# Routed experts with the wholly filled tiles placed last, and the output copied ahead of them

### What does this kernel compute?

```python
x = L0_attn_x                                   # (4, 512, 256): N = 2048 tokens of D = 256
xn = layernorm(x)
out = x + attention(xn) + ffn(xn)

def ffn(x):                                     # 8 experts, 2 for each token
    topv, topi = top_k(softmax(x @ Wg + bg), 2)
    h = gelu(x @ W1[n] + b1[n])                 # 256 -> 512, for each expert n
    h = gelu(h @ W2[n] + b2[n])                 # 512 -> 512
    eo = h @ W3[n] + b3[n]                      # 512 -> 256
    return sum over the 2 chosen n of topv * eo
```

### Which lines change?

Tiles are of two kinds now. Those that an expert fills wholly stand at the end of the 39, expert by expert; the at most one partly filled tile of each expert stands at the front, and tiles that nobody uses lie between. At most 14 tiles come before the filled ones, so the first 16 adds hold all slots that name a spare row. Behind the 16th add SyncE copies `sums` to the output; the 17th add waits for that copy, and it and all later ones go to the output itself. To place the slots VectorE runs seven more small operations in the routing (RT_STEPS 29 to 36), three of them on 128x128 elements, and three more operations where it counts the expert of each tile. GpSimd has one more set-up memset and wait.

```diff
-        sums_of = [in_big(NE + 5) for _ in range(3)] + [sb("tiles_before", [P, NE + 5], F32)[:, :]]
-        ctile = sums_of[0][:, 5:NE + 5]
-        base = sums_of[3][:, 4:NE + 4]
+        sums_of = [in_big(2 * (NE + 5)).rearrange("p (c e) -> p c e", c=2) for _ in range(3)]
+        sums_of.append(sb("tiles_before", [P, 2, NE + 5], F32)[:, :, :])
+        fulls, others = [sums_of[0][:, c, 5:NE + 5] for c in range(2)]
+        fulls_before, others_before = [sums_of[3][:, c, 4:NE + 4] for c in range(2)]
...
+        IN_OUT = 16
+        assert NT + (2 * N - NE * (P - 1)) // -P <= IN_OUT
...
-            sp.wait_ge(added, 16 * NT)
+            sp.wait_ge(added, 16 * IN_OUT)
             sp.dma_start(out.rearrange("b (p t) d -> (b p) (t d)", p=P // B),
                          sums[0:N].rearrange("(p t) d -> p (t d)", p=P)).then_inc(out_saved, 16)
             sp.wait_ge(out_saved, 16)
+            sp.wait_ge(added, 16 * NT)
...
+            own.wait()
+            own.done(pool.memset(sums_of[0][:, 0, 4:5], -float(NT)))
             own.wait()
...
                 pool.wait_ge(y_biased, j + 1)
-                pool.indirect_dma_start(out=sums, out_offset=bass.IndirectOffsetOnAxis(
+                if j == IN_OUT:
+                    pool.wait_ge(out_saved, 16)
+                to = sums if j < IN_OUT else out.rearrange("b t d -> (b t) d")
+                pool.indirect_dma_start(out=to, out_offset=bass.IndirectOffsetOnAxis(
...
             do(dve.tensor_tensor(full, cnt.unsqueeze(2).to_broadcast([P, NE, TT]),
-                                 thr.unsqueeze(1).to_broadcast([P, NE, TT]), ALU.is_gt))
-            do(dve.tensor_reduce(ctile, full, X, ALU.add))
+                                 thr.unsqueeze(1).to_broadcast([P, NE, TT]), ALU.is_ge))
+            do(dve.tensor_reduce(fulls, full, X, ALU.add))
+            do(dve.tensor_scalar(full128, fulls, float(P), None, ALU.mult))
+            do(dve.tensor_tensor(others, cnt, full128, ALU.is_gt))
             max_parts(0, 0)
             remainder(10)
             for k in range(3):
                 at, by = slice(4, NE + 4), slice(4 - (1 << k), NE + 4 - (1 << k))
-                do(dve.tensor_tensor(sums_of[k + 1][:, at], sums_of[k][:, at], sums_of[k][:, by], ALU.add))
-            do(dve.tensor_scalar(base128, base, float(P), None, ALU.mult))
-            do(dve.tensor_tensor(pos, bank[7][:, 0:TT * NE].rearrange("p (t e) -> p t e", e=NE),
-                                 base128.unsqueeze(1).to_broadcast([P, TT, NE]), ALU.add))
+                do(dve.tensor_tensor(sums_of[k + 1][:, :, at], sums_of[k][:, :, at], sums_of[k][:, :, by], ALU.add))
+            ranks_in = bank[7][:, 0:TT * NE].rearrange("p (t e) -> p t e", e=NE)
...
+            do(dve.scalar_tensor_tensor(out=full_at, in0=fulls, scalar=-1.0, in1=fulls_before,
+                                        op0=ALU.mult, op1=ALU.subtract))
+            do(dve.scalar_tensor_tensor(out=other_by, in0=others_before, scalar=float(P), in1=full128,
+                                        op0=ALU.mult, op1=ALU.subtract))
+            do(dve.scalar_tensor_tensor(out=full_by, in0=full_at, scalar=float(P), in1=other_by,
+                                        op0=ALU.mult, op1=ALU.subtract))
+            do(dve.tensor_tensor(eq, ranks_in, over_t(full128), ALU.is_lt))
+            do(dve.tensor_tensor(pos, ranks_in, over_t(other_by), ALU.add))
+            do(dve.tensor_tensor(eq, eq, over_t(full_by), ALU.mult))
+            do(dve.tensor_tensor(pos, pos, eq, ALU.add))
             remainder(11)
...
-                e.then_wait(dve.tensor_tensor(past, tile_no[:, :].unsqueeze(2).to_broadcast([P, NT + 1, NE - 1]),
-                                              base[:, 1:NE].unsqueeze(1).to_broadcast([P, NT + 1, NE - 1]),
-                                              ALU.is_ge))
-                e.then_wait(dve.tensor_reduce(texp_f, past, X, ALU.add))
+                for first, count in ((others_before[:, 1:NE], texp_f), (full_at[:, 0:NE - 1], texp_g)):
+                    e.then_wait(dve.tensor_tensor(past, tile_no[:, :].unsqueeze(2).to_broadcast([P, NT + 1, NE - 1]),
+                                                  first.unsqueeze(1).to_broadcast([P, NT + 1, NE - 1]), ALU.is_ge))
+                    e.then_wait(dve.tensor_reduce(count, past, X, ALU.add))
+                e.then_wait(dve.tensor_tensor(texp_f, texp_f, texp_g, ALU.subtract))
                 dve.tensor_copy(texp[:, :], texp_f).then_inc(texp_ready, 1)
```

More of the change, by code:

```diff
@@ L156, in build @@
         sums_at = taken[0]
-        sums_of = [in_big(NE + 5) for _ in range(3)] + [sb("tiles_before", [P, NE + 5], F32)[:, :]]
-        ctile = sums_of[0][:, 5:NE + 5]
-        base = sums_of[3][:, 4:NE + 4]
-        base128 = in_big(NE)
+        sums_of = [in_big(2 * (NE + 5)).rearrange("p (c e) -> p c e", c=2) for _ in range(3)]
+        sums_of.append(sb("tiles_before", [P, 2, NE + 5], F32)[:, :, :])
+        fulls, others = [sums_of[0][:, c, 5:NE + 5] for c in range(2)]
+        fulls_before, others_before = [sums_of[3][:, c, 4:NE + 4] for c in range(2)]
+        full_at = sb("full_at", [P, NE], F32)[:, :]
+        full128 = in_big(NE)
+        other_by = in_big(NE)
+        full_by = in_big(NE)
         slot_f = in_big(2 * TT)
@@ L235, in build @@
         texp_f = xg[:, 1, D - NT - 1:D]
-        assert (NT + 1) * (NE - 1) <= 2 * D - NT - 1
+        texp_g = xg[:, 1, D - 2 * (NT + 1):D - NT - 1]
+        assert (NT + 1) * (NE - 1) <= 2 * D - 2 * (NT + 1)
         freed = d_all[:, :, :, :, :].rearrange("p g t s n -> p (g t s n)")
@@ L439, in build @@
         SMALL_IN = 16 * (1 + 4 + 2 + 1)
-        CONSTS = 23
-        RT_STEPS = 29
+        CONSTS = 24
+        RT_STEPS = 36
         FIRST = 4
@@ L600, in _ @@
             own.done(pool.memset(sums_of[3], 0.0))
-            own.done(pool.memset(big[:, sums_at:sums_at + 3 * (NE + 5)], 0.0))
+            own.done(pool.memset(big[:, sums_at:sums_at + 6 * (NE + 5)], 0.0))
+            own.wait()
+            own.done(pool.memset(sums_of[0][:, 0, 4:5], -float(NT)))
             own.wait()
@@ L615, in _ @@
                                allow_small_or_imprecise_dtypes=True))
-            own.done(pool.iota(thr, pattern=[[P, TT]], base=0, channel_multiplier=0,
+            own.done(pool.iota(thr, pattern=[[P, TT]], base=P, channel_multiplier=0,
                                allow_small_or_imprecise_dtypes=True))
@@ L1096, in _, with over_t @@
                 at, by = slice(4, NE + 4), slice(4 - (1 << k), NE + 4 - (1 << k))
-                do(dve.tensor_tensor(sums_of[k + 1][:, at], sums_of[k][:, at], sums_of[k][:, by], ALU.add))
-            do(dve.tensor_scalar(base128, base, float(P), None, ALU.mult))
-            do(dve.tensor_tensor(pos, bank[7][:, 0:TT * NE].rearrange("p (t e) -> p t e", e=NE),
-                                 base128.unsqueeze(1).to_broadcast([P, TT, NE]), ALU.add))
+                do(dve.tensor_tensor(sums_of[k + 1][:, :, at], sums_of[k][:, :, at], sums_of[k][:, :, by], ALU.add))
+            ranks_in = bank[7][:, 0:TT * NE].rearrange("p (t e) -> p t e", e=NE)
+            def over_t(v):
+                return v.unsqueeze(1).to_broadcast([P, TT, NE])
+            do(dve.scalar_tensor_tensor(out=full_at, in0=fulls, scalar=-1.0, in1=fulls_before,
[8 more added lines that the diff above has]
+            do(dve.tensor_tensor(pos, pos, eq, ALU.add))
             remainder(11)
```

### What did one profiled run look like?

How to read it: one execution, slowest core, us unless ns; L and a number is a source line. 1 busy time by engine, 2 the same in 40 slices (tenths; PEclk the granted TensorE clock), 3 DMA queues, 4 the chain that set the end, 5 groups by cost and what they waited for, 6 DMA issues and landing times.

```text
span 647.9 us, 17503 instructions
## 1 busy us (share of the span) xinstructions
PE 598.1 (92%) x5565; PEld 430.7 (66%) x5566; DVE 388.4 (60%) x618; ACT 347.8 (54%) x890; POOL 323.4 (50%) x478
## 2 busy tenths in 40 slices
PE   5998869999999999999788999999999999999991
PEld 4753324444444444444367999999999999999980
DVE  4847759999999999998854333333333444333320
ACT  1653558888888888888523334434333334434330
POOL 5213546676677766777542253344344443334321
PEclk9998879999999999999899999999999999999996
DMA  6557863423243323334476122111211222122214
GB/s 206 196 157 256 282 183 100 115 66 115 80 131 86 105 82 108 97 98 124 147 250 224 23 43 40 32 32 32 40 32 33 40 40 40 32 32 32 31 18 146
DMA packets 56901, 63.72 MB, mean 98 GB/s; under 512 B 8376, under 2 KB 49032, under 8 KB 56720
## 3 DMA queue, kind: packets, MB, share of 16 engines
q1 hardware_dynamic: 44832, 50.53, 24.8%
q0 software_dynamic: 8704, 10.39, 9.7%
q10 hardware_dynamic: 3344, 2.54, 1.2%
HBM read 40.87 MB, written 24.32 MB: 101 GB/s over the span
## 4 chain that ended last, share of the span: by engine, by line
PE 71%; DVE 12%; DMA 5%; issue 4%; ACT 2%; POOL 2%; SPq 1%; DVEq 1%; POOLq 0%; ACTq 0%
PE pair L1510 31%; PE bank L1532 10%; DVE mx L1004 9%; PE bank L1378 7%; PE bank L1366 4%; PE bank L1325 4%; PE pair L1300 4%; PE pair L1306 2%; ACT shared L875 2%; PE bank L1387 2%; PE bank L1503 1%; DMA slot_rows<-pair_now,at_now 1%; DMA sums<-d_all,token_i 1%; DMA big<-mT 1%; PE bank L1337 1%
## 5 line engine op out<-in xcount | busy, mean ns | idle before, releaser
L1004 DVE TENSOR_REDUCE mx<-pair 128x4 f32<-128x512 f32 (+2 forms) x192 | 192.2, 1041 | 17.8 <-PE pair L1306 15.5
L875 ACT ACTIVATE shared<-bank 128x512 f32<-128x512 f32 (+2 forms) x384 | 180.6, 522 | 37.3 <-PE bank L1366 32.3
L934 ACT ACTIVATE d_all<-pair,b12T 128x128 f32<-128x128 f32 x312 | 89.3, 368 | 158.8 <-PE pair L1510 158.8
L756 POOL DMA_INDIRECT sums<-d_all,token_i x39 | 62.8, 1609 | 156.1 <-DVE d_all L1234 99.0
L711 POOL TENSOR_SCALAR_AFFINE_SELECT shared<-shared 128x512 f32<-128x512 f32 x128 | 82.0, 641 | 62.2 <-ACT shared L875 54.6
L1234 DVE SCALAR_TENSOR_TENSOR d_all<-vbuf,slot_sb,d_all 128x256 f32<-128x256 f32 x39 | 18.9, 485 | 120.0 <-ACT d_all L941 120.0
L1378 PE MATMUL bank<-shared,vbuf 128*32 128x512 f32 (+3 forms) x1024 | 90.3, 447 | 0.4 <-POOL shared L711 0.2
L1366 PE MATMUL bank<-big 50*128 50x256 bf16 (+3 forms) x512 | 68.1, 304 | 10.3 <-DMA big<-mT 5.5
L1532 PE MATMUL bank<-shared,d_all 128*128 x312 | 73.7, 380 | 1.4 <-ACT d_all L934 1.4
L1510 PE MATMUL pair<-d_all,x_all 128*128 128x128 f32 x640 | 74.7, 275 | 0.0
L1510 PEld LDWEIGHTS pair<-d_all,x_all 128*128 128x128 f32 x640 | 73.1, 192 | 0.1
(11 more groups left out here) (183 smaller groups left out, 747.6 us busy)
## 6 DMA issues: line engine op xcount, KB each, us to landing
big<-in_L_ffn_W SPq DMA_DIRECT2D x20, 512.0 KB, 3.7
big<-q_stack SPq DMA_DIRECT2D x64, 96.0 KB, 2.4
big<-k_stack SPq DMA_DIRECT2D x64, 96.0 KB, 2.4
shared<-in_L_ffn_W SPq DMA_DIRECT2D x8, 512.0 KB, 6.2
q_stack<-big SPq DMA_DIRECT2D x8, 384.0 KB, 3.3
k_stack<-big SPq DMA_DIRECT2D x8, 384.0 KB, 3.2
x_all<-in_L_attn_x SPq DMA_DIRECT2D x4, 512.0 KB, 9.1
q_stack<-big SPq DMA_DIRECT2D x8, 256.0 KB, 3.1
```

Source lines behind the costliest of these rows:

```text
L756: pool.indirect_dma_start(out=sums, out_offset=bass.IndirectOffsetOnAxis(ap=token_i[:, j:j + 1], axis=0), in_=ybuf[:, j % 2, :], in_offset ...
L875: act.activation(pt[kb][:, 2 * h + c0:2 * h + c0 + heads, :], src, ACT.Exp, scale=SCALE).then_inc(exp_done, 1)
L934: ins = act.activation(hT[layer][:, q, c, :], bank[2 * layer + q][:, c * P:(c + 1) * P], ACT.Gelu, bias=b12T[:, bass.ds((layer * NE + e) * ...
L1004: dve.tensor_reduce(top[:, :, c0:c0 + heads, t], src, X, ALU.max).then_inc(s_read, 1)
```

### What were the times without the change?

| | |
|---|---|
| time, median of 3 | 648.62 us (647.71 to 652.42) |
| profiled execution, its own time | 649.88 us |
| its span | 647.9 us |
| mean granted TensorE clock | 0.978 |
| PE busy | 598.1 us (92%) |
| VectorE busy | 388.4 us (60%) |
| ScalarE busy | 347.8 us (54%) |
| GpSimd busy | 323.4 us (50%) |
| chain that ended last | PE 71%, DVE 12%, DMA 5%, issue 4% |

### Faster or slower?

Change in run time: +0.38%.

| | before | after |
|---|---|---|
| time, median of 20 | 649.04 us (647.57 to 653.21) | 651.66 us (649.68 to 653.21) |
| ratio, with its 95% interval | | 1.0038 (1.0027 to 1.0049) |
| span of the profiled execution | 647.9 us | 650.8 us |

The change makes the kernel slower by 0.4%, some 2.5 us, where 6.6 us of gain were forecast. The page of the kernel after: its span, the engines' busy times, and the chain that ended last.

What follows compares the result with a forecast made beforehand. The prediction took the final add and copy, and VectorE's routing chain, as bounding: 648.6 - 8.3 + 1.8 + 0.1 = 642.2 us, with a little absorbed 642.0 us, range 640.0 to 643.8.

Steps and rivals of the forecast that it cites:

- two large terms: 8.3 us taken off at the end by moving the copy, and 1.8 us added in the routing by seven operations.
- The copy's 8.3 us: At the kernel's end: the copy only waits for the adds, so moving it ahead takes its whole 8.3 us off.
- nothing else runs: At the end only the last add and then the copy to the output run, the span ending 0.4 us after it.
- The routing's 1.8 us: In the routing: four small operations at 0.20 us and three large at 0.32 us on VectorE's chain, counted in full.
- a little of this be absorbed later: After the routing: a little of its delay is absorbed, taking the summed 642.2 us to 642.0 us.
- forecast 12.4: In the loop: the 17th add goes about 12.4 us behind the 16th, 2 to 3 us later; PE should not notice.
- forecast 0.1 longer: At the end: the last add's landing takes 0.1 us longer, as the last tiles now add to scattered rows.
- The operations for the tiles' experts: Operations counting each tile's expert run where the chain lies elsewhere; nothing counted for them.
- The strongest way to the other side: In the loop: a far longer copy holds the 17th add and gathers, PE stalls, 651 us; slower given chance 0.04.

### Why was the prediction wrong?

The forecast was 642.0 us, faster by 1%; the kernel takes 651.66 us, ratio 1.0038. It was a sum of two large terms, and both were wrong in size, to the same side.

**The main cause** of the measured outcome: the new order of the tiles costs 4.9 us, because its operations on VectorE stand on the path that PE's next projection waits for (with the last seven of them put behind that wait, about 1 us is left), and moving the copy gives back only 2.6 us, because GpSimd's drain at the end of its program, 9.8 us long, had been running beside that copy and now stands alone. With the new order alone the kernel took 653.71 us (ratio 1.0076), with the copy alone moved 646.20 us (ratio 0.9960); 0.76% - 0.40% is 0.36%, the measured 0.38%.

**The copy's 8.3 us.** The prediction said that the copy only waits for the adds, that nothing else runs at the end, and that moving the copy takes all of its 8.3 us off. The step that failed is "nothing else runs": the rows showed SyncE's last instruction, and the end of the span was taken for the end of that queue. GpSimd drains from the issue of the last add at 635.4 to 645.2, an instruction of its sequencer that the busy shares don't count, and the copy landed at 647.5. What could come off was the distance between the two, 647.5 - 645.2 = 2.3 us; measured with the copy alone moved, 2.6 us. The trace before held a hint: the last link of its chain is GpSimd's queue, from 635.40, not the copy. Two runs, both with the copy moved, show that the tail is this drain. With the last three adds left out and GpSimd still waiting for the last result, the span ended 8.2 us behind the last bias; with GpSimd not waiting either, 0.2 us behind it.

**The routing's 1.8 us.** The prediction counted seven operations at the pace of their neighbours, took them in full, and let a little of this be absorbed later. The operations did cost that: four small ones at 0.20 and three at 0.32 are 1.8 us in the trace after too. Two steps failed behind it. First, two operations ran longer beside GpSimd: `max_parts` took 1.03 us and the last small one 1.01 us, where their like take 0.17, and each ended within 0.04 us of a GpSimd operation that had started before it. That is 0.86 + 0.84 us, less 0.57 us that one operation of the kernel before lost in the same way: 1.1 us. So PE's projection came 1.8 + 1.1 = 2.9 us later (62.52 against 59.61). Second, the delay was not absorbed but grew: by the runs with the new order alone the cost is 4.9 us (by the interval 3.6 to 6.3). PE idled longer and its clock stayed at half from 61.6 to 71.8 us, where it had been at half from 59.5 to 62.9, so that PE stood 4.5 us behind at 72 us. Through the transfers of the attention's first units that became 4.4 us at 121 us, which stayed to 304, and in the loop it was 5.3.

The Trainium skill, page "SBUF — State Buffer", section "SBUF: two separate sides", says that VectorE and GpSimd share a pair of ports as an exclusive lock, which a VectorE operation with two SBUF inputs needs against a GpSimd operation that reads SBUF, and that whichever starts second waits for the whole of the other. The trace agrees: the three operations that ran longer (the two above and the one of the kernel before) have two SBUF inputs, and an addition with one input in PSUM ran in 0.29 us at 58.44 of the kernel before beside a GpSimd operation (58.34 to 59.49). No run here tried this lock by itself.

How the 2.0 us between 2.9 and 4.9 divide stays open. They are not the half clock by itself: with part of PE's gap ahead of the late projection filled by transposes, the next projection was back at full clock and PE 2.0 us ahead of the changed kernel, yet the kernel took 652.12 us (ratio 1.0049), and its lead was 0.1 us at 121 us. But they hang on what happens at this wait: with the last seven operations put behind the remainder that PE waits for, and every operation still done, the kernel took 648.70 us beside 650.45 us (ratio 0.9975). That is 1.5 parts in a thousand, 1 us, above the run with the copy alone moved, and the intervals of the two overlap. In its trace this 1 us does not come from the routing: PE was 0.2 us ahead of the kernel before from 121 to 310 us, and fell 1.1 us behind by the loop, 0.9 us of it in a batch of transposes at half clock near 319 us. The projection behind the wait ran at full clock in that run, in 1.97 us in place of 3.61 before, so it does not tell the wait and the clock apart.

**What was right.** The copy beside the loop cost nothing that shows: the 17th add went out 13.0 us behind the 16th (forecast 12.4), GpSimd waited 7.7 us once, and PE was busy 20.00 of 20.00 us there. The last add lands 3.7 us after its issue, against 3.5 (forecast 0.1 longer). The operations for the tiles' experts did no harm that shows: the loop's start moved by 5.3 us in all, 4.4 us of it by 121 us, and on the chain the rest came near 323 us, where a batch of PE's transposes took 1.50 us in place of 1.03, and with two transfers, 4.57 us against 4.31 and 5.71 against 5.42. The strongest way to the other side, a stall in the loop, did not come about; the kernel became slower by a way that the prediction had not listed.

### What carries over to other kernels?

Before an instruction at the end is moved away, ask of every engine when its program really ends: the chain's last link names the engine, and the sequencer's instructions at the program's closing line show a drain that the busy shares leave out. In every kernel here some 8 us of drain followed GpSimd's last work; end GpSimd's program early, or keep other work beside its drain. And operations added to a routing or set-up phase should first be asked whose wait they lengthen: the new order cost 4.9 us with its last seven operations ahead of the remainder that PE waited for, and about 1 us with them behind it.

### What did the runs show of the hardware?

- At the end of its program GpSimd drains for 7.83 us where its last indirect DMA was issued 18 us or 6 us before (the last three adds left out, with and without GpSimd's wait for their results), and for 9.78 us (before, after, and the four other kernels that keep the last add) where that one is still being issued. The drains of the other engines took 1.6 us on PE, 0.50 us on VectorE and ScalarE and 0.01 us on SyncE.
- An operation of VectorE on 128x8 or 128x16 elements took 0.16 to 0.18 us in the routing. Those that began beside a GpSimd operation under way and read two SBUF inputs took 0.73 to 1.11 us there and ended within 0.04 us of it.
- A lead of 2.0 us on PE at 69 us, ahead of the attention, was worth 0.1 us fifty microseconds later, where PE's gap had been filled. A gain in a phase whose next steps wait for loads and stores has to be read where those have landed.
